# Scores on three PSUM banks, turned reciprocals on the banks of queries and keys

## The chip, the cores and the metric

The kernel runs on one NeuronCore of a Trainium2 chip. The metric is the device time of one execution in microseconds (us); smaller is better. Four engines compute: PE (the matrix engine), DVE (vector), ACT (scalar) and POOL. SP issues DMAs. Each engine runs its own instructions in the order in which they are written, and waits on semaphores for the others.

## The reference, cut to what matters

Four graph layers follow each other on x of shape (32, 256, 128), each with a residual and a layer norm. The change touches only the third, an attention with 4 heads of 32 features and a mask:

```python
qkv = h @ W
q, k, v = (qkv[0], qkv[1], qkv[2])
mask = jnp.where(adj == 0, -jnp.inf, 0.0)
scores = jnp.einsum('bhid,bhjd->bhij', q, k) / np.sqrt(HEAD_DIM) + mask
attn = jax.nn.softmax(scores, axis=-1)
out = jnp.einsum('bhij,bhjd->bhid', attn, v)
...
x = _layernorm(x + _L2_gnn_ref(x, L2_gnn_W, adj), axis=-1)
```

## The kernel before

Two graphs at a time make a pair t; there are T = 16 pairs. On each engine a function `attend(t, u, k)` holds one pass of the attention stage; it is called for t = 0 to 18, the middle ones in a hardware loop that is unrolled by two. A pass has eight slots, j = 0 to 7. A pair has eight score units: unit j covers two heads, one graph and 128 queries. In each slot every engine works on another unit, shifted by a lag (`S_LAG` 4, `EXP_LAG` 5, `TURN_LAG` 7, `AV_LAG` 9, `RC_COPY_LAG` 10, `OUT_LAG` 11), so a pass works on pairs t to t-3.

I name the steps by letters with the unit in brackets:

- **Q, K**: PE projects the queries (slot 1) and the keys (slot 2) of pair t into banks 0 and 1. ACT and DVE split each into a high and a low part (`spl`, lines 1063 and 792).
- **V**: in slot 6, PE projects the values of pair t-1 into bank 0, and ACT copies them out in slot 7 (line 1054). In PE's order V stands between the turn of unit 6 and the scores of unit 2.
- **S(j)**: PE computes two 128x256 score tiles (`bank<-stk`). DVE adds the mask and finds each row's bound (line 756), ACT takes the exponentials (line 1030).
- **T(j)**: PE turns (transposes) the exponentials into bank 5 or 6 (line 1367); DVE copies five of the eight units (line 774), ACT units 1, 4 and 6 (line 1040).
- **RC(b)**: for each graph b of a pair, POOL spreads the reciprocals of the row sums and PE turns them (line 1378) in slot 4 (b = 0) and slot 0 (b = 1). ACT copies the result to `att_out` (line 1046, "RC copy") in slot 5 (b = 0) and slot 1 (b = 1).
- **AV(b)**: right after RC(b), PE multiplies the turned exponentials with the values into bank 2 (`bank<-pts`), and DVE multiplies the result by the reciprocals (line 782).

PE's order within a pass is, from slot 4 on: S(0) T(5) RC(0) AV(0), S(1) T(6), V S(2) T(7), S(3) T(0), and in the next pass S(4) T(1) RC(1) AV(1), Q S(5) T(2), K S(6) T(3), S(7) T(4). ACT's order in slot 5 is: exponentials of unit 0, copy of T(6), RC copy of b = 0. Every matmul is issued through one helper, line 1133, so the tile names tell them apart.

Banks before: 0 for Q and V, 1 for K, 2 for AV, 3 and 4 for the scores in turn, 5 and 6 for the turns, 7 for RC alone. A semaphore counts what was read out of a bank: `mx` for scores, `rc_c` for RC copies, `v_c` for V, `q_hi`/`q_lo` and `k_hi`/`k_lo` for queries and keys.

Of the kernel before, what the change touches and what calls it, by code (L numbers as in the profile page):

```python
# [13 lines left out]
P = 128  # L14
# [8 lines left out]
def past(t, k):  # L23

    return not isinstance(t, int) or t >= k
# [16 lines left out]
def inside(t, total):  # L42

    return not isinstance(t, int) or 0 <= t < total
# [11 lines left out]
def cols(t, n):  # L56
    return slice(t * n, (t + 1) * n) if isinstance(t, int) else bass.ds(t * n, n)


def build_program(nc, x_tok, x_feat, adj, adj_t, w1_t, w2_t, cols1, cols2, wg0, bg0, wg1, bg1,  # L60
                  wih_t, whh_t, bih, bhh, w_qkv, w_lin_t, w_val_t, a, w_out_t, src, dst, edge_cols, out):
    B, N, D = x_tok.shape
# [4 lines left out]
    T = B // PAIR  # L67
    W = PAIR * N
# [6 lines left out]
    with ExitStack() as ctx:  # L75
# [6 lines left out]
        bank = [ctx.enter_context(nc.psum_tensor(f"bank{i}", [P, 512], F32)) for i in range(8)]  # L82
# [26 lines left out]
        ident = sb("ident", [P, P])  # L109
# [58 lines left out]
        with ExitStack() as second:  # L168
# [8 lines left out]
        att_out, stk, spl, pts = stage(("att_out", [P, TOK], F32), ("stk", [P, 2, 2, HEADS, 512], F32R),  # L177
                                       ("spl", [P, 2, 4, 512], F32R), ("pts", [P, 8, 512], F32))
# [52 lines left out]

        S_LAG, EXP_LAG, TURN_LAG, RC_LAG, AV_LAG, RC_COPY_LAG, OUT_LAG = 4, 5, 7, 6, 9, 10, 11
        ACT_TURNS = (1, 4, 6)

        def turned(j, by_act):

# [296 lines left out]
        def _(dve):  # L533
            n = 0
# [210 lines left out]
            def attend(t, u, k):  # L745
                for j in range(8):
                    w = unit(t, u, j, S_LAG, T)
                    if w:
                        t0, _, j0 = w
                        r = parts(j0)[2]  # L750
                        dve.wait_ge(s["s_done"], 8 * t0 + (j0 + 1))
                        if past(t0, 1):
                            dve.wait_ge(s["tp"], 8 * t0 + (j0 - 7))
                        dve.sem_inc(s["max_on"], 1)
                        for h in range(2):
                            ins = dve.tensor_tensor_reduce(pr(j0)[:, h * N:(h + 1) * N], bank[3 + j0 % 2][:, h * N:(h + 1) * N],  # L756
                                                           mbias[:, r, h, :], -1.0, -NEG, ALU.add, ALU.min,
                                                           den[:, j0, h:h + 1])
                        ins.then_inc(s["mx"], 1)
                    w = unit(t, u, j, RC_LAG, T)  # L760
                    if w and w[2] % 4 == 3:
                        t1, _, j1 = w
                        b = j1 // 4
                        dve.wait_ge(s["ex"], 8 * t1 + (j1 + 1))
                        if past(t1, 1):
                            dve.wait_ge(s["rc_b"], 2 * t1 + (b - 1))
                        dve.reciprocal(den[:, 4 * b:4 * b + 4, 4:6], den[:, 4 * b:4 * b + 4, 2:4]).then_inc(s["rc"], 1)
                    w = unit(t, u, j, TURN_LAG, T)
                    if w and w[2] not in ACT_TURNS:
                        t2, _, j2 = w  # L770
                        dve.wait_ge(s["tp"], 8 * t2 + (j2 + 1))
                        if past(t2, 1):
                            dve.wait_ge(s["av"], 2 * t2 + (j2 // 4 - 1))
                        dve.tensor_copy(pt(j2), bank[5 + j2 % 2][:, :]).then_inc(s["tp_d"], 1)  # L774
                    w = unit(t, u, j, OUT_LAG, T)
                    if w and w[2] % 4 == 3:
                        t3, _, j3 = w
                        b = j3 // 4
                        o = att_out[:, cols(t3, W)][:, b * N:(b + 1) * N]
                        dve.wait_ge(s["av"], 2 * t3 + (b + 1))  # L780
                        dve.wait_ge(s["rc_c"], 2 * t3 + (b + 1))
                        dve.tensor_tensor(o, bank[2][:, b * N:(b + 1) * N], o, ALU.mult).then_inc(s["av_c"], 1)
                    for at_j, pe_done, hi, lo, x, scale in ((Q_AT, "q_pe", "q_hi", "q_lo", 0, DH ** -0.5),
                                                            (K_AT, "k_pe", "k_hi", "k_lo", 1, 1.0)):
                        if j == at_j and inside(t, T):
                            dve.wait_ge(s[pe_done], t + 1)
                            dve.wait_ge(s[hi], t + 1)
                            if past(t, 2):
                                for g in range(2):
                                    dve.wait_ge(s[f"stk{g}{u}"], k * 96)  # L790
                                dve.wait_ge(s["al"], 4 * t - 4)
                            dve.scalar_tensor_tensor(spl[:, u, 2 * x + 1, :], bank[x][:, :], scale,  # L792
                                                     spl[:, u, 2 * x, :].bitcast(F32), ALU.mult, ALU.subtract)\
                                .then_inc(s[lo], 1)
# [87 lines left out]
        def _(act):  # L882
# [138 lines left out]
            def attend(t, u, k):  # L1021
                for j in range(8):
# [19 lines left out]
                    if w and w[2] % 4 == 3:  # L1042
                        t3, _, j3 = w
                        b = j3 // 4
                        act.wait_ge(s["rc_t"], 2 * t3 + (b + 1))
                        act.activation(att_out[:, cols(t3, W)][:, b * N:(b + 1) * N], bank[7][:, b * N:(b + 1) * N],  # L1046
                                       ACT.Copy).then_inc(s["rc_c"], 1)
                    old = older(t, u, k, 1, T)
                    if j == V_COPY_AT and old:
# [81 lines left out]
        def _(pe):  # L1131
# [181 lines left out]
            def attend(t, u, k):  # L1313
                for j in range(8):
                    for at_j, x, done in ((Q_AT, 0, "q_pe"), (K_AT, 1, "k_pe")):
                        if j == at_j and inside(t, T):
                            pe.wait_ge(s["xs_a"], t + 1)
                            if x == 0 and past(t, 2):
                                pe.wait_ge(s["v_c"], t - 1)
                            elif x == 0 and past(t, 1):  # L1320
                                for name in ("q_hi", "q_lo"):
                                    pe.wait_ge(s[name], t)
                            if x == 1 and past(t, 1):
                                for name in ("k_hi", "k_lo"):
                                    pe.wait_ge(s[name], t)
                            mm(bank[x][:, :], wqkv[:, x * D:(x + 1) * D], xs_r(u)).then_inc(s[done], 1)
# [3 lines left out]
                    if j == V_AT and old:  # L1330
                        tv, uv, _ = old
                        if inside(t, T):
                            for name in ("q_hi", "q_lo"):
                                pe.wait_ge(s[name], t + 1)
                        else:
                            pe.wait_ge(s["v_c"], tv)
                        for q in range(4):
                            ins = mm(bank[0][:, q * P:(q + 1) * P], xs_r(uv)[:, q * P:(q + 1) * P], wqkv[:, 2 * D:3 * D])
                        ins.then_inc(s["v_pe"], 1)
                    w = unit(t, u, j, S_LAG, T)  # L1340
                    if w:
                        t0, u0, j0 = w
                        k0 = (u - back_of(j, S_LAG)) // 2 + k
                        hp, b, r = parts(j0)
                        if j0 in (0, 2):
                            pe.wait_ge(s[f"stk{hp}{u0}"], k0 * 96 + 96)
                            pe.wait_ge(s["al"], 4 * t0 + (2 * hp + 2))
                        if j0 >= 2 or past(t0, 1):
                            pe.wait_ge(s["mx"], 8 * t0 + (j0 - 1))
                        o = bank[3 + j0 % 2]  # L1350
                        for h in range(2):
                            ins = mm(o[:, h * N:(h + 1) * N], stk[:, u0, 0, 2 * hp + h, b * N + r * P:b * N + (r + 1) * P],
                                     stk[:, u0, 1, 2 * hp + h, b * N:(b + 1) * N])
                        ins.then_inc(s["s_done"], 1)
# [16 lines left out]
                    if w and w[2] % 4 == 3:  # L1371
                        t3, u3, j3 = w
                        b = j3 // 4
                        pe.wait_ge(s["rc_b"], 2 * t3 + (b + 1))
                        if b or past(t3, 1):
                            pe.wait_ge(s["rc_c"], 2 * t3 + b)
                        for r in range(2):
                            ins = pe.transpose(bank[7][:, b * N + r * P:b * N + (r + 1) * P], rc_r(b, r), ident[:, :])
                        ins.then_inc(s["rc_t"], 1)
                        pe.wait_ge(s["tp_a"], N_ACT * t3 + turned(j3, True))  # L1380
                        pe.wait_ge(s["tp_d"], N_DVE * t3 + turned(j3, False))
                        if b == 0:
                            pe.wait_ge(s["v_c"], t3 + 1)
                        if b or past(t3, 1):
                            pe.wait_ge(s["av_c"], 2 * t3 + b)
                        for m in range(NB):
# [163 lines left out]
```

## Time and profile before

| what | value |
|---|---|
| time, median of 3 runs | 889.41 us (888.72 to 891.48) |
| time of the profiled execution | 889.68 us |
| its span, first to last instruction | 887.9 us |
| mean granted TensorE clock | 0.979 of full |
| busy: PE, weight loads, DVE, ACT, POOL | 818.8, 621.9, 665.2, 643.5, 180.8 us |
| attention stage (first to last score or output row) | about 541 to 742 us |

Busy times are sums over the whole span; a busy PE is not PE at its peak, because its matmuls are pipelined. The four layers have different limits, so only the stretch of the attention says what this change meets. In a timeline, a row gives its start, its duration and, in brackets, how long its engine had been idle before it and what released it.

### The profile page before, as it was taken

To read this page: it belongs to the slowest core of one execution; us is meant where nothing else is said; L and a number is where in the kernel's file an instruction comes from. 1 tells how busy PE (TensorE), PEld (TensorE's weight loads), DVE (VectorE), ACT (ScalarE), POOL (GpSimd) and SP (SyncE) were. 2 spreads that over 40 slices of the span, in tenths; PEclk is the share of its full clock that TensorE was granted. 3 is DMA by queue.
4 is the path that set the end of the run, shared out by engine and by line. 5 is a ranking of instruction groups with operands and counts; after the bars stand their busy time and mean duration, and the time that the engine had idled before them with its cause. 6 is when DMAs were issued, how large, how long until landed. Compare 5 with 4: busy or idle time off the path is not lost.

```text
span 887.9 us, 16683 instructions
## 1 busy us (share of the span) xinstructions
PE 818.8 (92%) x4798; PEld 621.9 (70%) x4798; DVE 665.2 (75%) x1631; ACT 643.5 (72%) x1470; POOL 180.8 (20%) x235
## 2 busy tenths in 40 slices
PE   7999998988899999999999696999999998999895
PEld 6665335988778779998777234766666674499895
DVE  5337796777598888778667985888888886666785
ACT  2555686555697876778555395999999997857697
POOL 1000000110000202000003905554445530115400
PEclk8999999999999999999999798999999999999999
DMA  3243001000000000000000006665556540000023
GB/s 96 84 132 145 0 1 47 1 1 0 25 1 1 3 21 1 1 1 1 1 1 0 0 1 143 144 133 117 118 130 142 121 92 1 1 1 2 13 85 96
DMA packets 37797, 42.26 MB, mean 48 GB/s; under 512 B 5360, under 2 KB 23920, under 8 KB 37232
## 3 DMA queue, kind: packets, MB, share of 16 engines
q1 hardware_dynamic: 36320, 41.17, 18.4%
q10 hardware_dynamic: 1296, 0.42, 0.2%
q8 instruction: 28, 0.46, 0.2%
q14 instruction: 25, 0.20, 0.1%
q0 software_dynamic: 128, 0.00, 0.0%
HBM read 12.21 MB, written 4.19 MB: 18 GB/s over the span
## 4 chain that ended last, share of the span: by engine, by line
PE 55%; DVE 17%; ACT 17%; issue 8%; ACTq 1%; DVEq 0%; DMA 0%; POOL 0%; SPq 0%; POOLq 0%
PE bank L1133 52%; ACT ring L1030 7%; DVE ring L687 2%; PE bank L1367 2%; ACT hl_hi L967 2%; DVE ring L722 1%; DVE hl_lo L732 1%; ACT y_hi L987 1%; DVE ring L756 1%; ACT spl L1063 1%; DVE hl_hi L730 1%; DVE pts L774 1%; ACT ring L948 1%; ACT att_out L1046 1%; DVE ring L710 1%
## 5 line engine op out<-in xcount | busy, mean ns | idle before, releaser
L1010 ACT ACTIVATE ring<-bank,bl 128x512 f32<-128x512 f32 (+1 forms) x252 | 154.4, 656 | 57.5 <-PE bank L1133 55.9
L1030 ACT ACTIVATE ring<-ring,den 128x256 f32<-128x256 f32 x256 | 127.4, 502 | 14.4 <-DVE den L756 14.2
L756 DVE CUSTOM_DVE_ANT_0 ring<-bank,mbias 128x256 f32<-128x256 f32 x256 | 96.2, 418 | 26.7 <-PE bank L1133 26.7
L1133 PE MATMUL bank<-hl_hi,w_hi 128*128 128x512 f32 (+1 forms) x252 | 93.7, 372 | 3.4 <-DVE hl_lo L732 3.4
L1133 PE MATMUL bank<-hl_hi,w_lo 128*128 128x512 f32 (+1 forms) x252 | 93.6, 371 | 0.0
L1133 PE MATMUL bank<-hl_lo,w_hi 128*128 128x512 f32 (+1 forms) x252 | 93.5, 371 | 0.0
L1367 PE MATMUL bank<-ident,ring 128*128 128x128 f32 x512 | 78.3, 276 | 4.6 <-DVE pts L774 1.8
L492 POOL CAST stk<-spl 32x1024 fp32r<-32x1024 f32 x64 | 66.2, 1035 | 79.9 <-DVE spl L792 70.1
L1133 PE MATMUL bank<-stk 128*128 128x256 f32 x256 | 72.3, 365 | 7.3 <-DVE den L756 6.1
L1133 PEld LDWEIGHTS bank<-stk 128*128 128x128 f32 x256 | 41.0, 191 | 36.3 <-DVE den L756 21.2
L1367 PEld LDWEIGHTS bank<-ident,ring 128*128 128x128 f32 x512 | 57.7, 141 | 11.7 <-DVE pts L774 7.3
L1133 PE MATMUL bank<-ring,cent 128*128 128x512 f32 x96 | 52.7, 634 | 12.0 <-DVE ring L742 8.9
L1133 PE MATMUL bank<-ring,w 128*128 128x512 f32 x128 | 59.3, 597 | 2.1 <-DVE O L626 1.2
L707 DVE TENSOR_TENSOR ring<-ring,CELL 128x512 f32<-128x512 f32 (+1 forms) x36 | 22.6, 627 | 45.9 <-ACT ring L1010 45.9
L1133 PEld LDWEIGHTS bank<-hl_hi,w_hi 128*128 128x128 f32 x252 | 47.8, 190 | 11.9 <-DVE hl_lo L732 4.3
L774 DVE COPY pts<-bank 128x512 f32<-128x512 f32 x80 | 54.1, 676 | 0.7 <-PE bank L1367 0.7
L461 POOL TENSOR_TENSOR hl_sum<-hl_hi,hl_lo 128x512 f32<-128x512 f32 x16 | 26.8, 1709 | 133.2 <-DVE hl_lo L732 133.2
L1133 PEld LDWEIGHTS bank<-hl_hi,w_lo 128*128 128x128 f32 x252 | 47.9, 190 | 7.8
L1133 PEld LDWEIGHTS bank<-hl_lo,w_hi 128*128 128x128 f32 x252 | 47.8, 190 | 7.6
L1133 PE MATMUL bank<-hs_hi,w_hi 128*128 128x512 f32 (+1 forms) x144 | 52.1, 362 | 0.2 <-DVE hs_lo L732 0.2
L1133 PE MATMUL bank<-hs_lo,w_hi 128*128 128x512 f32 (+1 forms) x144 | 52.0, 361 | 0.0
L1133 PE MATMUL bank<-hs_hi,w_lo 128*128 128x512 f32 (+1 forms) x144 | 51.9, 361 | 0.0
(217 smaller groups left out, 2112.8 us busy)
## 6 DMA issues: line engine op xcount, KB each, us to landing
stk<-spl SPq DMA_DIRECT2D x192, 128.0 KB, 2.4
ring<-in_x_tok SPq DMA_DIRECT2D x32, 128.0 KB, 2.2
X<-in_x_feat SPq DMA_DIRECT2D x4, 1024.0 KB, 7.8
out_x<-ring SPq DMA_DIRECT2D x32, 128.0 KB, 1.8
ring<-in_wih_t SPq DMA_DIRECT2D x4, 256.0 KB, 2.6
ring<-in_whh_t SPq DMA_DIRECT2D x4, 256.0 KB, 2.9
adjs<-in_adj SPq DMA_DIRECT2D x1, 256.0 KB, 2.9
adjt<-in_adj_t SPq DMA_DIRECT2D x1, 256.0 KB, 3.3
```

The lines of the kernel that those rows point to most:

```text
L461: pool.tensor_tensor(hl_sum[:, cols(c, W)], hi, lo, ALU.add).then_inc(s["hl_sum"], 1)
L492: pool.tensor_copy(stk[at_p, u1, :, h, :], spl[at_p, u1, q:w + 1:w - q, :].bitcast(F32))\
L687: dve.tensor_tensor(rows4(x), rows4(bank[4 * y + u2][:, :]), bgb[:, y].to_broadcast([P, 4, D]), ALU.add).then_inc(s[f"y{y}_copied"], 1)
L707: dve.tensor_tensor(ring[:, 10 + u, 0:width], fg, cell, ALU.mult).then_inc(s["prod"], 1)
L710: dve.tensor_tensor(cell, ig, gg, ALU.mult).then_inc(s["c_done"], 1)
L756: ins = dve.tensor_tensor_reduce(pr(j0)[:, h * N:(h + 1) * N], bank[3 + j0 % 2][:, h * N:(h + 1) * N], mbias[:, r, h, :], -1.0, -NEG, ALU. ...
L774: dve.tensor_copy(pt(j2), bank[5 + j2 % 2][:, :]).then_inc(s["tp_d"], 1)
L967: act.activation(pairs(hl_hi, t3, u3), z, ACT.Relu).then_inc(s["z1_copied"], 1)
L1010: act.activation(ring[:, 2 * gate + u, 0:width], bank[2 * gate + u][:, 0:width], ACT.Tanh if gate == 2 else ACT.Sigmoid, bias=bl[:, p - 1, ...
L1030: ins = act.activation(pr(j0)[:, h * N:(h + 1) * N], pr(j0)[:, h * N:(h + 1) * N], ACT.Exp, scale=-1.0, bias=den[:, j0, h:h + 1], accum_ou ...
L1133: return pe.matmul(o, l, r, start=first, stop=last)
L1367: ins = pe.transpose(bank[5 + j2 % 2][:, q * P:(q + 1) * P], pr(j2)[:, q * P:(q + 1) * P], ident[:, :])
```

## The change

The scores of a unit go to bank 3, 4 or 7 by a table, `S_BANK`. `S_BACK[j]` is how many units back the same bank was last used: 3, 3, 2, 2, 5, 3, 3, 3 for units 0 to 7 (before, 2 for all). PE's wait on `mx` ahead of S(j) looks that far back. Bank 7 is no longer free for RC, so RC(0) is turned into bank 0 and RC(1) into bank 1. This brings other waits: RC(0) now also waits until V of the same pair and the queries have been read out of bank 0, RC(1) until the keys have been read; V (for all but the first pair) waits for the RC copy of b = 0 of the pair before it; K, from pass 3 on, waits for the RC copy of b = 1. RC no longer waits for the RC copy before it.

```diff
+        S_BANK = {2: 3, 3: 4, 4: 7, 5: 3, 6: 4, 7: 7, 0: 3, 1: 4}
+        S_BACK = {j: next(n for n in range(1, 9) if S_BANK[(j - n) % 8] == S_BANK[j]) for j in range(8)}
...
-                            ins = dve.tensor_tensor_reduce(pr(j0)[:, h * N:(h + 1) * N], bank[3 + j0 % 2][:, h * N:(h + 1) * N],
+                            ins = dve.tensor_tensor_reduce(pr(j0)[:, h * N:(h + 1) * N], bank[S_BANK[j0]][:, h * N:(h + 1) * N],
...
-                        act.activation(att_out[:, cols(t3, W)][:, b * N:(b + 1) * N], bank[7][:, b * N:(b + 1) * N],
+                        act.activation(att_out[:, cols(t3, W)][:, b * N:(b + 1) * N], bank[b][:, b * N:(b + 1) * N],
...
+                            if x == 1 and past(t, 3):
+                                pe.wait_ge(s["rc_c"], 2 * t - 4)
...
                             pe.wait_ge(s["v_c"], tv)
+                        if past(tv, 1):
+                            pe.wait_ge(s["rc_c"], 2 * tv - 1)
                         for q in range(4):
...
-                        if j0 >= 2 or past(t0, 1):
-                            pe.wait_ge(s["mx"], 8 * t0 + (j0 - 1))
-                        o = bank[3 + j0 % 2]
+                        if j0 >= S_BACK[j0] or past(t0, 1):
+                            pe.wait_ge(s["mx"], 8 * t0 + (j0 - S_BACK[j0] + 1))
+                        o = bank[S_BANK[j0]]
...
-                        if b or past(t3, 1):
-                            pe.wait_ge(s["rc_c"], 2 * t3 + b)
+                        if b == 0:
+                            pe.wait_ge(s["v_c"], t3 + 1)
+                        if b or inside(t3 + 2, T):
+                            for name in (("q_hi", "q_lo"), ("k_hi", "k_lo"))[b]:
+                                pe.wait_ge(s[name], min(t3 + 3, T) if isinstance(t3, int) else t3 + 3)
                         for r in range(2):
-                            ins = pe.transpose(bank[7][:, b * N + r * P:b * N + (r + 1) * P], rc_r(b, r), ident[:, :])
+                            ins = pe.transpose(bank[b][:, b * N + r * P:b * N + (r + 1) * P], rc_r(b, r), ident[:, :])
                         ins.then_inc(s["rc_t"], 1)
...
-                        if b == 0:
-                            pe.wait_ge(s["v_c"], t3 + 1)
```

No engine's instructions change their order; only what they wait for does. On PE in the second pass of the loop's body, slots 5 and 6, the order before is this (the first two rows are S(1), the next four T(6) with its waits, the last two V; the waits stand in brackets):

```order
L1133 MATMUL bank<-stk 128x256 [waits mx]
L1133 MATMUL bank<-stk 128x256
L1358 REGISTER_ALU
L1363 REGISTER_ALU [waits ex]
L1367 MATMUL bank<-ident,ring 128x128 [waits tp_a]
L1367 MATMUL bank<-ident,ring 128x128 x3
L1133 MATMUL bank<-wqkv,ring 128x128 [waits q_lo,q_hi]
L1133 MATMUL bank<-wqkv,ring 128x128 x3
```

And this is the same place after the change:

```order
L1136 MATMUL bank<-stk 128x256 [waits mx]
L1136 MATMUL bank<-stk 128x256
L1365 REGISTER_ALU
L1370 REGISTER_ALU [waits ex]
L1374 MATMUL bank<-ident,ring 128x128 [waits tp_a]
L1374 MATMUL bank<-ident,ring 128x128 x3
L1343 REGISTER_ALU [waits q_lo,q_hi]
L1136 MATMUL bank<-wqkv,ring 128x128 [waits rc_c]
L1136 MATMUL bank<-wqkv,ring 128x128 x3
```

The place of V is the same, and its first matmul now waits on `rc_c`, the count of ACT's RC copies.

## Rows read from the trace of the kernel before

**Rows 1.** Stretches: us, then busy us (instructions) by engine, granted clock, DMA.

```profile
core 0: us, PE busy (x) PEld busy (x) DVE busy (x) ACT busy (x) POOL busy (x), PEclk, DMA share, GB/s
642.78:655.23 12.45, 11.81 (x98) 8.47 (x97) 10.72 (x44) 11.50 (x42) 6.25 (x9) 1.00 0.57 126
...
108.00:120.00 12.00, 10.36 (x23) 3.83 (x22) 9.93 (x20) 6.26 (x11) 0.86 (x1) 1.00 0.00 0
```

**Rows 2.** Waits over four periods, 616.17 to 665.97: sum, times, longest.

```profile
DVE ring L756 <- PE bank L1133: 6.9, 8, 1.2
...
PE bank L1133 <- DVE den L756: 1.7, 4, 0.4
```

**Rows 3.** Timeline from V: start, duration, engine, line, idle and releaser.

```profile
642.78 1.06 PE L1133 MATMUL bank<-wqkv,ring 128*128 128x128 f32 x8
...
643.59 0.49 PE L1133 MATMUL bank<-stk 128*128 128x256 f32 x2
...
644.36 0.42 DVE L756 CUSTOM_DVE_ANT_0 ring<-bank,mbias 128x256 f32<-128x256 f32 x1 [0.52 <-PE bank L1133]
...
645.06 0.69 DVE L774 COPY pts<-bank 128x512 f32<-128x512 f32 x1
645.19 0.30 PEld L1133 LDWEIGHTS bank<-stk 128*128 128x128 f32 x2 [0.24 <-DVE den L756]
...
645.80 0.42 PEld L1367 LDWEIGHTS bank<-ident,ring 128*128 128x128 f32 x4 [0.31 <-DVE pts L774]
...
647.61 1.12 PE L1133 MATMUL bank<-ring,wqkv 128*128 128x512 f32 x2
...
648.17 0.80 PE L1133 MATMUL bank<-stk 128*128 128x256 f32 x2
...
649.24 1.02 PE L1133 MATMUL bank<-ring,wqkv 128*128 128x512 f32 x2
649.25 0.42 DVE L756 CUSTOM_DVE_ANT_0 ring<-bank,mbias 128x256 f32<-128x256 f32 x1 [1.20 <-PE bank L1133]
649.40 0.37 ACT L1046 ACTIVATE att_out<-bank 128x256 f32 x1
```

**Rows 4.** Timeline, the rest of the same period to the next V.

```profile
649.70 0.80 PE L1133 MATMUL bank<-stk 128*128 128x256 f32 x2
...
651.22 0.41 DVE L756 CUSTOM_DVE_ANT_0 ring<-bank,mbias 128x256 f32<-128x256 f32 x1
...
652.04 0.51 PE L1133 MATMUL bank<-stk 128*128 128x256 f32 x2 [0.43 <-DVE den L756]
...
652.65 0.42 PEld L1367 LDWEIGHTS bank<-ident,ring 128*128 128x128 f32 x4 [0.31 <-DVE pts L774]
...
653.44 0.42 DVE L756 CUSTOM_DVE_ANT_0 ring<-bank,mbias 128x256 f32<-128x256 f32 x1
...
654.24 0.51 ACT L1030 ACTIVATE ring<-ring,den 128x256 f32<-128x256 f32 x1 [0.64 <-DVE den L756]
...
655.23 1.06 PE L1133 MATMUL bank<-wqkv,ring 128*128 128x128 f32 x8
655.24 0.49 ACT L1030 ACTIVATE ring<-ring,den 128x256 f32<-128x256 f32 x1
...
656.23 0.58 ACT L1040 ACTIVATE pts<-bank 128x512 f32<-128x512 f32 x1
...
656.70 0.37 ACT L1046 ACTIVATE att_out<-bank 128x256 f32 x1
```

**Rows 5.** Timeline: V and the RC copy of b = 0, pass 2.

```profile
555.71 1.06 PE L1133 MATMUL bank<-wqkv,ring 128*128 128x128 f32 x8
...
556.79 0.36 ACT L1046 ACTIVATE att_out<-bank 128x256 f32<-128x256 f32 x1
```

**Rows 6.** Timeline: the same two in pass 16, the last V.

```profile
728.54 1.06 PE L1133 MATMUL bank<-wqkv,ring 128*128 128x128 f32 x8
...
729.35 0.36 ACT L1046 ACTIVATE att_out<-bank 128x256 f32<-128x256 f32 x1
```

**Rows 7.** Timeline: PE waits for an ACT copy, pass 1.

```profile
547.43 0.58 ACT L1054 ACTIVATE ring<-bank 128x512 f32<-128x512 f32 x1
...
548.15 1.10 PE L1133 MATMUL bank<-ring,wqkv 128*128 128x512 f32 x2 [0.76 <-ACT ring L1054]
```

## The prediction

> **What bounds the kernel now.** The change touches only the attention stage, so I read the busy times of that stage first, then the waits there, and then followed one steady period row by row. From one V to the next is 12.45 us, in which PE is busy 11.81 us, ACT 11.50 and DVE 10.72, at a granted clock of 1.00 [rows 1]. No engine is full; the three hand work to each other in a ring. The waits name the partners: over four periods DVE idles 6.9 us for PE's scores, and PE 1.7 us for DVE's mask step, which frees a score bank [rows 2]. The second is what a third bank can remove, so the question is whether those waits lie on the ring that sets the 12.45 us.
>
> I followed the ring from V at 642.78. S(2) starts 0.81 us later, at 643.59, directly behind V. DVE stood idle for it 0.52 us and takes it at 644.36; its copy of T(7) follows at 645.06 and ends at 645.75. T(1) needs that copy, since both use bank 6: its weight load starts at 645.80, released by it. RC(1), AV(1), Q at 647.61 and S(5) at 648.17 follow without a gap of waiting. DVE has idled 1.20 us when it takes S(5) at 649.25 [rows 3]. From there DVE works without idling, over S(6) at 651.22, to S(7) at 653.44. ACT idles 0.64 us until that bound is there and starts exp(7) at 654.24; then come exp(0) at 655.24, the copy of T(6) at 656.23 and the RC copy at 656.70 [rows 4]. In the kernel before, that tail on ACT lies beside PE's V and does not close the ring.
>
> **The change, part by part.**
>
> *The third score bank.* Two waits in a period are for a bank that now is free earlier. S(4) is held until 645.19, 0.24 us of weight-load idling [rows 3], and S(0) until 652.04, 0.43 us of PE idling [rows 4]. S(4) will now look five units back and S(0) three, so both waits vanish. But behind each stands a turn that waits for DVE's copy: T(1) is released at 645.80 [rows 3], T(5) at 652.65 [rows 4], and both idled another 0.31 us for it after the scores had gone. PE gets to those turns sooner and waits longer. DVE takes S(4) and S(0) only after other work that it has in front of them. So I price the third bank at 0. If nothing hid it, the gain would be 0.24 + 0.43 = 0.67 us a period; that is the bound below zero. S(2) and S(3) still look two back, and neither idles for it.
>
> The Trainium skill has a rule that speaks for the change: "Perfetto Trace Analysis", section "Optimization Strategy", takes a gap that repeats over a stretch of the kernel as a possible sign that SBUF or PSUM is short for the next tile. The repeating gaps are in the rows, and by that rule the kernel would come out 15 x 0.67 = 10 us faster from the bank alone. The rows behind the gaps, the turns' own waits, say it gets none of that, and I go by the rows.
>
> *V waits for the RC copy.* RC(0) is now turned into bank 0, and V goes into the same bank. V starts at 655.23; the RC copy of that pass starts at 656.70 and takes 0.37 us, so it ends at 657.07 [rows 4]. V cannot start before. From the end of an ACT copy to a matmul that waited for it the trace shows 548.15 - (547.43 + 0.58) = 0.14 us [rows 7]. V would start at 657.21, or 1.98 us late. Queued behind V on PE are S(2), T(7), S(3) and all the rest, and S(2) has no slack at all, since DVE already idles 0.52 us for it [rows 3]. Nothing covers the wait.
>
> Does it come back in full each period? The new ring is: V to S(7) on DVE, 653.44 - 642.78 = 10.66 us [rows 3, 4]; S(7) to exp(7), 0.80; exp(7) to exp(0), 1.00; exp(0) to the copy of T(6), 0.99; to the RC copy, 0.47; its 0.37 and the 0.14 of release. The sum is 14.43 us, against 12.45: again 1.98 more. The piece of 10.66 us holds only if each step in it stays tied as now. Those on PE from V to T(1) and to S(5) are tied by PE's order and by the one DVE copy; those on DVE from S(5) to S(7) are DVE's own work back to back. ACT is not late anywhere in it: exp(2) would wait for DVE's bound of S(2), ready 0.77 + 0.80 us after S(2) starts, that is about 2.4 us after V. Three such units at 0.99 us each and two copies at 0.47 then run without a wait and reach the RC copy of b = 1 at 2.4 + 3.0 + 0.9 = 6.3 us after V, where it is 649.40 - 642.78 = 6.62 now [rows 3, 4].
>
> *K waits for the RC copy of b = 1.* Now K starts at 649.24, and that RC copy runs from 649.40 to 649.77 [rows 3]. Released 0.14 us later, at 649.91, K would be 0.67 us late; with ACT ahead by 0.3 us as just worked out, 0.35. What is late next is S(6), now at 649.70 and done for DVE about 0.8 us later, 650.5; DVE takes it only at 651.22 [rows 4]. The slack is 0.7 us, so K costs 0, and 0.67 us is the bound above.
>
> *RC's own waits.* RC(0) now waits for the queries' two reads, RC(1) for the keys'; in PE's order they come a whole group of scores and turns after those reads. RC(0)'s wait on V was there before, a few instructions later. Price 0, covered by the turn that waits for DVE in front of each RC [rows 3, 4]; without that cover the most it could be is 0.1 us.
>
> **The sum.** V waits in passes 2 to 16, 15 times. In pass 2, V starts at 555.71 and the RC copy at 556.79 for 0.36: 556.79 + 0.36 + 0.14 - 555.71 = 1.58 us [rows 5]. In pass 16 it is 729.35 + 0.36 + 0.14 - 728.54 = 1.31 us [rows 6]. The 13 between cost 1.98 each, 25.7 us. Together 1.6 + 25.7 + 1.3 = 28.6 us. The profiled execution took 889.68 us with a span of 887.9, and lies 0.3 us from the median of 889.41. I expect a span near 916.5 and a median of 889.4 + 28.6 = 918.0 us.
>
> **The rivals.**
>
> *K's wait is on the ring too.* If S(6) matters more than I think, up to 0.67 us in each of 13 periods is added: 8.7 us, 926.7 us. For it: K is in front of S(6) and T(3), and T(3)'s copy releases T(5). Against it: the 0.7 us of slack. Chance 0.10.
>
> *The third bank pays after all, beside V's wait.* If T(1) and T(5) come free earlier in the new rhythm, 0.67 us in 15 passes comes back, 10 us: 908.0 us. For it: PE idles for `mx` in every period now [rows 2]. Against it: DVE's copies of T(7) and T(3) stand behind S(2) and S(6), whose place the bank doesn't move. Chance 0.10.
>
> *Faster: V's wait is hidden and the bank pays.* It needs the RC copy to end 1.98 us sooner against V. ACT could only do that if exp(7) came sooner, because the third bank lets DVE run ahead: DVE's two waits for scores are 0.52 and 1.20 us in a period [rows 3]. If the bank removed both, 1.72 us, the V wait would shrink to 0.26, and the period would be near 12.45 + 0.26 - 0.67 = 12.04, 6 us less in all: about 883 us. It decides from 1.98 us on. Against it: S(2) is late behind V, not for its bank, and S(5) late behind AV(1) and Q. Chance 0.03. That the waits only cancel, with no change of time, gets 0.02.
>
> *The clock falls.* PE would stand still about 2 us in every 14.4, a busy share of 11.81 / 14.43 = 0.82. In the stretch from 108 to 120 us PE is busy 10.36 of 12 us, 0.86, at a granted clock of 1.00, the 2.4 GHz level [rows 1]. That is the nearest row, and slightly busier. If the clock fell to 1.2 GHz throughout, PE's 11.81 us would take up to 23.6, 9 us more in each of 13 periods, some 1035 us; falling now and then, some tens of microseconds. The Trainium skill speaks of this danger: "TensorE: Matmul & The Clock Gate", section "A second HAM failure mode: psum-queue depth-cycling", tells of a kernel whose PE idles briefly between groups of matmuls as it cycles through PSUM, and whose clock then swings. The trace of the attention stage, where PE already idles in each period, shows no such swing: 1.00. Chance 0.05.
>
> **How the numbers follow.** My forecast has 0.70: the V wait in full and nothing else, with its own range of 914 to 922 us (0.14 us of release more or less and a first and last pass that differ). With the first two rivals 0.90 lies from 908 to 927. Small differences from no change, 0.3%, are about what a measurement of this kernel can tell. Faster by more than that: 0.03; within: 0.02; slower: 0.95.
>
> **What the profile would show.** A PE wait in front of V in each pass, released by ACT's RC copy, of about 2 us; V from 14.3 to 14.5 us apart; ACT's copy of T(6) and RC copy back to back ahead of each V; no PE wait on DVE's mask step for S(4) and S(0), with the waits for DVE's copies longer instead, near 0.5 us each; K waiting for ACT some 0.3 us without moving DVE; clock 1.00. I would be wrong if V's wait were shorter than 1.5 us, if the V-to-V time held beside a wait of 2 us, or if other passes than 2 to 16 changed.

## The result and the profile after

The changed kernel takes 923.0 us (median of 4 runs, 920.65 to 925.7), the kernel before 890.44 us beside it. The ratio is 1.038, with a 95% interval of 1.036 to 1.040: slower. The forecast was 918.0 us, with a range of 908 to 927. The profiled execution has a span of 921.1 us, 33.2 us more than before.

The engines do the same work as before; what grew is the span around it. This is part 1 of the page of the changed kernel: busy us, share of the span, instructions.

```profile
span 921.1 us, 16733 instructions
...
PE 820.7 (89%) x4798; PEld 626.7 (68%) x4798; DVE 666.4 (72%) x1631; ACT 646.7 (70%) x1470; POOL 180.7 (20%) x235
```

The waits of three periods of the changed kernel, from the V at 644.51 to the one at 689.04, answer to [rows 2], which covers four. The columns are again the sum, the number and the longest in us.

```profile
DVE ring L759 <- PE bank L1136: 12.2, 6, 3.3
...
ACT ring L1033 <- DVE den L759: 8.9, 10, 2.3
...
PE bank L1136 <- ACT att_out L1049: 5.7, 5, 1.7
...
PE bank L1374 <- DVE pts L777: 1.9, 5, 0.5
```

Two waits of PE on ACT's copy of the turned reciprocals are new: V's, 1.7 us three times, and K's, 0.27 us twice here (in other periods it is 0.34). DVE now idles 4.1 us a period for PE's scores, against 1.7 before [rows 2]. PE's wait on DVE's mask step is gone from PE's list, and the one on DVE's turned copies has grown in its place.

One period of the changed kernel, answering to [rows 3] and [rows 4]:

```profile
644.10 0.36 ACT L1049 ACTIVATE att_out<-bank 128x256 f32 x1
...
644.51 1.16 PE L1136 MATMUL bank<-wqkv,ring 128*128 128x128 f32 x8 [1.72 <-ACT att_out L1049]
...
645.43 0.48 PE L1136 MATMUL bank<-stk 128*128 128x256 f32 x2
...
646.19 0.42 DVE L759 CUSTOM_DVE_ANT_0 ring<-bank,mbias 128x256 f32<-128x256 f32 x1 [2.50 <-PE bank L1136]
...
646.78 0.48 PE L1136 MATMUL bank<-stk 128*128 128x256 f32 x2
...
647.63 0.42 PEld L1374 LDWEIGHTS bank<-ident,ring 128*128 128x128 f32 x4 [0.57 <-DVE pts L777]
...
651.08 0.42 DVE L759 CUSTOM_DVE_ANT_0 ring<-bank,mbias 128x256 f32<-128x256 f32 x1 [1.21 <-PE bank L1136]
...
651.50 1.12 PE L1136 MATMUL bank<-ring,wqkv 128*128 128x512 f32 x2 [0.27 <-ACT att_out L1049]
...
652.06 0.80 PE L1136 MATMUL bank<-stk 128*128 128x256 f32 x2
...
653.14 0.42 DVE L759 CUSTOM_DVE_ANT_0 ring<-bank,mbias 128x256 f32<-128x256 f32 x1
...
656.17 0.51 ACT L1033 ACTIVATE ring<-ring,den 128x256 f32<-128x256 f32 x1 [0.64 <-DVE den L759]
...
658.63 0.37 ACT L1049 ACTIVATE att_out<-bank 128x256 f32 x1
```

V starts when the RC copy ends, at 644.46, plus 0.05 us. Everything behind it follows as in the old ring: S(2), DVE's bound of it with 2.50 us of idling where it had 0.52, the release of T(1) by DVE's copy, S(5), and at the far end exp(7) and the next RC copy at 658.63. S(4) at 646.78 starts without a wait now, and T(1) behind it waits longer, 0.57 us in place of 0.31 [rows 3].

The periods are not all alike, and here is what I had not forecast as the likeliest. These are stretches from V to V of the changed kernel: us, busy us (instructions) by engine, the granted clock, DMA share, GB/s. The last row holds 13 periods together.

```profile
644.51:659.05 14.54, 11.81 (x97) 8.48 (x97) 10.81 (x43) 11.81 (x41) 6.23 (x9) 1.00 0.49 109
659.05:674.51 15.46, 13.22 (x97) 10.08 (x97) 10.72 (x43) 11.84 (x41) 6.22 (x9) 0.89 0.46 101
...
555.24:749.25 194.01, 159.97 (x1249) 118.10 (x1249) 140.20 (x559) 153.07 (x521) 81.62 (x119) 0.96 0.48 107
```

Eight of the 13 periods take 14.49 to 14.63 us at a clock of 1.00. Five take 15.45 to 15.56 us at 0.89, that is, with part of the period at the 1.2 GHz level. The low part begins at V or while it runs. This is the V that opens the period from 584.26 to 599.82, one of the five:

```profile
584.26 1.99 PE L1136 MATMUL bank<-wqkv,ring 128*128 128x128 f32 x8 [1.72 <-ACT att_out L1049]
```

The same eight matmuls take 1.16 us in the period shown above. The granted clock is 1.00 in the 1.72 us before this V, 0.57 on average in the 4.00 us from it, and 1.00 in the remaining 11.56 us. The same 13 periods of the kernel before:

```profile
555.71:717.48 161.77, 153.46 (x1250) 110.21 (x1249) 139.16 (x559) 149.49 (x520) 80.72 (x118) 1.00 0.57 127
```

The 33.2 us of span come apart as follows. The 13 periods are 194.01 - 161.77 = 32.2 us longer: 13 x 2.13 = 27.7 us from a clean period of 14.57 us against 12.44, and 5 x 0.92 = 4.6 us from the lower clock. The last period, 749.25 to 761.71, is 12.46 us against 11.06, so 1.4 us more. The first, from V of pair 0 (at 540.24, before at 542.84) to V of pair 1, is 15.00 us against 12.87, so 2.1 us more; not all of that is V's wait, which is 1.42 us there, for the same period also takes 13.29 us in e2_early_copy below, where V doesn't wait. The stretch ahead of V of pair 0 is 2.6 us shorter; the change doesn't reach it, and its clock merely was higher in this execution (0.83 from 530 us on, before 0.73). Behind the last V both kernels take 159.4 us. 32.2 + 1.4 + 2.1 - 2.6 = 33.1.

### The profile page after: what moved, and what is told of

It is laid out like the page before. It is cut to its first block, busy times and chain, and to the rows that moved or that the text cites. A ratio compares the mean times of both kernels' runs of the same rounds, so it can differ in the third digit from the quotient of the medians.

```text
span 921.1 us, 16733 instructions
## 1 busy us (share of the span) xinstructions
PE 820.7 (89%) x4798; PEld 626.7 (68%) x4798; DVE 666.4 (72%) x1631; ACT 646.7 (70%) x1470; POOL 180.7 (20%) x235
## 4 chain that ended last, share of the span: by engine, by line
PE 58%; DVE 19%; ACT 11%; issue 9%; DVEq 1%; SPq 1%; DMA 1%; ACTq 0%
PE bank L1136 54%; PE bank L1374 3%; ACT ring L1033 2%; DVE ring L690 2%; DVE ring L759 2%; ACT hl_hi L970 2%; DVE ring L725 1%; DVE hl_lo L735 1%; DVE pts L777 1%; ACT y_hi L990 1%; DVE hl_hi L733 1%; DVE spl L795 1%; ACT att_out L1049 1%; ACT ring L951 1%; SPq L396 1%
## 5 line engine op out<-in xcount | busy, mean ns | idle before, releaser
L1374 PE MATMUL bank<-ident,ring 128*128 128x128 f32 x512 | 81.5, 284 | 12.2 <-DVE pts L777 12.2
L1136 PE MATMUL bank<-stk 128*128 128x256 f32 x256 | 74.8, 376 | 1.6 <-DMA stk<-spl 1.6
L1374 PEld LDWEIGHTS bank<-ident,ring 128*128 128x128 f32 x512 | 60.8, 146 | 18.2 <-DVE pts L777 11.7
L1136 PEld LDWEIGHTS bank<-stk 128*128 128x128 f32 x256 | 43.9, 205 | 23.2 <-DVE den L759 10.8
```

The costliest lines, as they stand in the source:

```text
L1136: return pe.matmul(o, l, r, start=first, stop=last)
L1374: ins = pe.transpose(bank[5 + j2 % 2][:, q * P:(q + 1) * P], pr(j2)[:, q * P:(q + 1) * P], ident[:, :])
```

## The experiments

"Before" below is the kernel before in runs on the same chip, between 888.7 and 889.5 us.

### Does V's wait alone make the loss? e1_v_wait_only

```diff
                             pe.wait_ge(s["v_c"], tv)
+                        if past(tv, 1):
+                            pe.wait_ge(s["rc_c"], 2 * tv - 1)
                         for q in range(4):
```

> The kernel before with one wait added: V, for every pair but the first, waits for ACT's copy of the turned reciprocals of graph 0 of the pair before. Banks stay as they were (scores on two, reciprocals on bank 7). My theory: this wait alone makes the whole loss, so it takes as long as the changed kernel, about 33 us over before (V to V 14.5 us, and the granted clock falls in a few periods as it did there). Rival, that the other new waits or the bank rotation carry a part: clearly less than +33 us, for instance +25.

It takes 921.0 us, a ratio of 1.037 (1.035 to 1.038). With every bank where it was, one wait slows the kernel by 32 us, nearly the whole loss. Three periods of its trace:

```profile
598.95:613.38 14.43, 12.08 (x96) 8.50 (x96) 10.72 (x43) 11.72 (x41) 6.23 (x9) 1.00 0.49 109
613.38:627.81 14.43, 12.09 (x96) 8.51 (x96) 10.72 (x43) 11.81 (x41) 6.23 (x9) 1.00 0.49 109
627.81:643.27 15.46, 13.23 (x96) 10.09 (x96) 10.72 (x43) 11.83 (x41) 6.23 (x9) 0.89 0.46 101
```

A clean period is 14.43 us, the sum that the prediction made for the new ring. In 4 of the 13 the clock falls here too. The changed kernel's clean periods are 0.14 us longer than these, which leaves a small part for something else.

### Is it K's wait? e4_k_wait_only

```diff
                             pe.wait_ge(s["xs_a"], t + 1)
+                            if x == 1 and past(t, 3):
+                                pe.wait_ge(s["rc_c"], 2 * t - 4)
```

> The kernel before with the other wait alone: K, from pass 3 on, waits for ACT's copy of the turned reciprocals of graph 1. My theory: 0.7 us of slack in front of the scores of unit 6 hide it, time of before within 0.3%. Rival: it is on the ring, up to 0.67 us in each of 13 periods, 8.7 us or 1% slower.

It takes 892.4 us, a ratio of 1.004 (1.003 to 1.005): neither the expected zero nor the rival's 8.7 us, but 3.7 us. The period is 12.72 us, 0.27 more than before, in place of 0 or 0.67. The rows of one K:

```profile
648.41 0.37 ACT L1046 ACTIVATE att_out<-bank 128x256 f32 x1
...
648.83 1.13 PE L1133 MATMUL bank<-ring,wqkv 128*128 128x512 f32 x2 [0.42 <-ACT att_out L1046]
649.39 0.81 PE L1133 MATMUL bank<-stk 128*128 128x256 f32 x2
649.62 0.69 DVE L792 SCALAR_TENSOR_TENSOR spl<-bank,spl 128x512 fp32r<-128x512 f32 x1
650.48 0.43 DVE L756 CUSTOM_DVE_ANT_0 ring<-bank,mbias 128x256 f32<-128x256 f32 x1 [0.17 <-issue]
```

K is released 0.05 us after the copy's end. S(6) starts at 649.39, and DVE takes it only 1.09 us later, though its row lasts 0.81. DVE's work before it (line 792) began at 649.62. Where S(6) is not late, DVE goes from that work to S(6) in 0.60 us, start to start, as in e1_v_wait_only; so it was ready at about 650.2. K's wait therefore reaches DVE and costs a quarter of a microsecond.

In the changed kernel K waits 0.27 or 0.34 us, and S(6) goes to DVE at 653.14, again 1.08 us after its start at 652.06. What that costs shows in the rows of a period, each counted from its V. DVE takes S(5) 6.57 us behind V both in e1_v_wait_only and in the changed kernel, and S(6) 8.54 us behind it in the first, 8.63 in the second, or 8.72 where K waits 0.34. The rows of e1_v_wait_only, to be held against those of the changed kernel above:

```profile
598.95 1.16 PE L1133 MATMUL bank<-wqkv,ring 128*128 128x128 f32 x8 [1.73 <-ACT att_out L1046]
...
605.52 0.42 DVE L756 CUSTOM_DVE_ANT_0 ring<-bank,mbias 128x256 f32<-128x256 f32 x1 [1.21 <-PE bank L1133]
...
606.89 0.68 DVE L792 SCALAR_TENSOR_TENSOR spl<-bank,spl 128x512 fp32r<-128x512 f32 x1
...
607.49 0.42 DVE L756 CUSTOM_DVE_ANT_0 ring<-bank,mbias 128x256 f32<-128x256 f32 x1
```

Every later row keeps that distance of 0.1 to 0.2 us up to the next V. So the difference enters at K and S(6), and the third score bank leaves no trace in it. I did not remove K's wait from the changed kernel alone.

### Is the third bank worth anything? e2_early_copy and e5_early_two_banks

ACT's RC copy moves one slot earlier and to the front of it (`RC_COPY_LAG` 9, the block ahead of the exponentials):

```diff
+                    w = unit(t, u, j, RC_COPY_LAG, T)
+                    if w and w[2] % 4 == 3:
...
+                        act.activation(att_out[:, cols(t3, W)][:, b * N:(b + 1) * N], bank[b][:, b * N:(b + 1) * N],
+                                       ACT.Copy).then_inc(s["rc_c"], 1)
                     w = unit(t, u, j, EXP_LAG, T)
```

> The changed kernel with ACT's copy of the turned reciprocals put one slot earlier and ahead of the exponentials of that slot, into the 0.64 us in which ACT idles. V's new wait should then be met when PE reaches it. My theory: the third score bank is worth nothing, so the time is that of the kernel before within 0.3% (V to V 12.4 to 12.5 us). Rival, that the third bank pays 0.67 us a period: about 10 us faster than before. Rival, that K's or the reciprocals' waits cost by themselves: 4 to 9 us slower than before.

It takes 888.9 us, a ratio of 1.000 (0.999 to 1.001). The new waits are all still in the code, and the third bank too; with the copy in ACT's gap neither V nor K waits for it in any pass:

```profile
662.84 0.39 ACT L1031 ACTIVATE att_out<-bank 128x256 f32 x1
663.43 0.51 ACT L1040 ACTIVATE ring<-ring,den 128x256 f32<-128x256 f32 x1 [0.21 <-DVE den L759]
...
664.42 1.06 PE L1136 MATMUL bank<-wqkv,ring 128*128 128x128 f32 x8
```

Its steady periods are 12.43 to 12.45 us. PE's wait on DVE's mask step is gone, as in the changed kernel; instead it idles 4.6 us in four periods for DVE's turned copies. The control has the same early copy on the two old score banks and bank 7:

> The kernel before (two score banks, reciprocals on bank 7) with ACT's copy of the turned reciprocals one slot earlier and ahead of the exponentials, as in e2_early_copy. Against that run it leaves out only the third score bank. Theory: the bank is worth nothing and the early copy neither, time of before within 0.3%, V to V 12.45 us. Rival: the copy's new place costs or gives something that the third bank cancelled in e2_early_copy, so this one differs from before by 0.5% or more.

It takes 889.0 us, a ratio of 1.000 (0.999 to 1.001). So the third score bank gives nothing in this order of PE's work, and neither does the place of the copy by itself.

### Are the long periods the clock? e3_fill_gap, e8_changed_again and e9_fill_again

```diff
                         if past(tv, 1):
+                            for _ in range(6):
+                                mm(bank[2][:, N:N + P], ident[:, :], ident[:, :])
                             pe.wait_ge(s["rc_c"], 2 * tv - 1)
```

The added matmuls write to a half of bank 2 that nobody reads at that time.

> The changed kernel with six unneeded 128x128 matmuls of the identity with itself ahead of V's wait, about 1.2 us of work in the 1.7 us in which PE idles there, into the half of bank 2 that nothing reads at that time. Theory: the periods of 15.5 us in the changed kernel are those in which the granted clock falls to the 1.2 GHz level after PE idled for V. With less idling the clock stays at 2.4 GHz, all periods are 14.5 to 14.6 us, and the kernel is 4 to 5 us faster than the changed one, +28 us over before. Rival, that the long periods come from something else and the clock only goes along: same time as the changed kernel, +33 us, or more for the added work.

Its V still waits, 0.38 us in place of 1.72, and all its 13 periods from V to V are 14.43 to 14.62 us at a clock of 1.00; from first to last they take 4.7 us less than in the changed kernel. But the whole kernel takes 921.8 us, a ratio of 1.036 (1.035 to 1.038), and not the 4 to 5 us less than 923.0 that I had expected. In this profile the attention stage began 2.3 us later and the part behind it took 1.5 us more than in the changed kernel's. So both kernels ran again side by side:

> The changed kernel once more, beside the next one on the same chip: 921 to 925 us, some periods from V to V of 15.5 us at a lower granted clock.

> The same kernel as e3_fill_gap (the changed one with six unneeded matmuls in V's gap, output unchanged), now beside the changed one. Its attention stretch was 4.7 us shorter, with no period at a lower clock, but its whole time was hardly less, and the clock was lower in other stages instead. Theory: those other stages differ by chance from run to run, so over the rounds it is 2 to 5 us faster than the changed kernel. Rival: no difference on the whole.

The changed kernel takes 921.4 us, a ratio of 1.038 (1.035 to 1.041), the filled one 919.9 us, 1.035 (1.033 to 1.037). The intervals overlap, so on the whole time a gain of 1 to 2 us is likely and not shown. On the stretch it is plain: this time the changed kernel's profile has three periods of about 15.46 us, no longer five, and its stretch is 2.0 us shorter for it. The filled one has none:

```profile
556.00:740.00 184.00, 166.34 (x1361) 124.48 (x1360) 136.59 (x543) 148.17 (x504) 78.86 (x115) 1.00 0.49 109
```

So work in the gap in front of V keeps the clock up, and without it the clock falls in some periods; how often differs from one execution to the next, and the runs of the changed kernel are spread over 5 us here and 7 us in e8_changed_again. The fill shortens the gap and makes PE busier over the whole period at once, and no run parts the two.

### A better use of the same bank: e11_turns_early_only

By the ring of [rows 3], T(1) waits for DVE's copy of T(7) because both use bank 6; in the same way T(5) waits for the copy of T(3). The bank that RC gives up can cut both links: T(1) and T(5) go to bank 7. The edit starts from e2_early_copy:

```diff
-        S_BANK = {2: 3, 3: 4, 4: 7, 5: 3, 6: 4, 7: 7, 0: 3, 1: 4}
+        S_BANK = {j: 3 + j % 2 for j in range(8)}
+        T_BANK = {0: 5, 1: 7, 2: 5, 3: 6, 4: 5, 5: 7, 6: 5, 7: 6}
+        T_BACK = {j: next(n for n in range(1, 9) if T_BANK[(j - n) % 8] == T_BANK[j]) for j in range(8)}
...
-                        if j2 >= 2 or past(t2, 1):
-                            jb = (j2 - 2) % 8
-                            tb = t2 - (j2 < 2)
+                        n2 = T_BACK[j2]
+                        if j2 >= n2 or past(t2, 1):
+                            jb = (j2 - n2) % 8
+                            tb = t2 - (j2 < n2)
```

> e2_early_copy with the third bank given to the turns in place of the scores, Q and V in their old places. Theory, by which the ring runs through DVE's copy of T(7) into T(1): with T(1) on its own bank that link is cut and the kernel is 3 to 6 us faster than before, where the third score bank gave 0. Rival: the link is replaced at once by the exponentials that T(1) also waits for, within 0.3% of before.

It takes 882.3 us against 889.5, a ratio of 0.993 (0.991 to 0.994): faster by 7 us, and faster than both kernels. Waits in about four of its periods, 616 to 665.6:

```profile
DVE ring L761 <- PE bank L1138: 5.6, 8, 1.1
...
ACT ring L1042 <- DVE den L761: 2.5, 8, 0.4
PE bank L1138 <- DVE den L761: 1.8, 4, 0.5
```

PE's wait for the turned copies has left the list, and the period is 12.1 to 12.2 us. From V of pair 1 to the last V it takes 168.1 us, before 172.8, so 4.7 us less; the rest of the 7 us lies outside these periods, and I have not placed it. The wait on the score bank is there as before [rows 2], 1.8 us; what it costs in this ring no run shows.

### The order on PE: e7_two_banks_qv_behind, e6_early_qv_behind and e10_turns_three_banks

DVE idles for S(2) and S(5), and both stand behind a projection on PE. Here Q and V are issued behind the scores of their slot. The edit moves two blocks of code and changes no line in them:

```diff
-                    for at_j, x, done in ((Q_AT, 0, "q_pe"), (K_AT, 1, "k_pe")):
+                    for at_j, x, done in ((K_AT, 1, "k_pe"),):
...
+                    for at_j, x, done in ((Q_AT, 0, "q_pe"),):
...
+                    if j == V_AT and old:
                     w = unit(t, u, j, TURN_LAG, T)
```

> The kernel before with Q and V put behind the scores of their slot on PE, and nothing else: two score banks, reciprocals on bank 7, the copy in its old place. It leaves out of e6_early_qv_behind the third score bank and the early copy. Theory: the gain of 6 us there comes mostly from the order, with a part from the third bank now that the scores follow closer on each other; this one is 2 to 4 us faster than before. Rival: the bank and the copy still give nothing, and it is 6 us faster too.

On the kernel before, 886.7 us, a ratio of 0.997 (0.996 to 0.998): 2.8 us faster, as expected.

> e2_early_copy (three score banks, early copy of the turned reciprocals) with Q and V put behind the scores of their slot on PE in place of ahead of them. DVE then gets S(2) and S(5) sooner, the two scores for which it idles 0.52 and 1.20 us in a period. Theory: the ring goes through Q and V, so the period falls to about 11.9 us and the kernel is 7 us faster than before, near 881 us. Rival: S(2) and S(5) then wait for their bank or ACT becomes the bound (11.3 us of work in a period), and the gain is under 3 us.

With the early copy and the third score bank, 883.3 us, 0.993 (0.991 to 0.995): 6 us faster, between the 7 expected and the rival's 3. The period is 12.05 to 12.23 us, where I had expected 11.9. It is 0.24 us less than in e7_two_banks_qv_behind (12.29 to 12.47), so behind another ring the same third score bank may be worth something; the early copy was changed with it, and the two were not parted in this order.

> e6_early_qv_behind with the free bank 7 given to the turns in place of the scores: turns rotate over 5, 6 and 7 so that T(1) and T(5) no longer wait for the copy of the turn two before, scores on 3 and 4 again. In e6_early_qv_behind PE idles 0.8 us a period for that copy (T(5)). Theory: the turns are where a third bank pays; period under 12 us, 3 us or more faster than e6_early_qv_behind. Rival: scores back on two banks wait for DVE's mask step, and it is no faster than e6_early_qv_behind.

It takes 882.4 us, 0.992 (0.991 to 0.994): 1 us less than e6_early_qv_behind, not 3, and no less than e11_turns_early_only. The order and the turns' bank do not add up: once T(1) and T(5) have their own bank, moving Q and V brings nothing more that the times show. What sets the last 12.1 us I have not settled.

## Why the prediction came out as it did

**The direction and the main mechanism were right.** V's wait on the RC copy slows every period by about 2 us, since S(2) behind it has no slack. e1_v_wait_only shows it alone at 32 us, clock falls included, and e2_early_copy, in which the wait is in the code and covered, shows none of it.

**The size of V's wait was right, its parts less so.** The clean period with V's wait alone is 14.43 us, as summed. The release took 0.05 us, not the 0.14 read from [rows 7]; but V to S(2) took 0.92 us, not 0.81, as V's weight load no longer runs ahead of the wait: it starts with V, at 644.51, where before it started 0.1 us ahead. The two errors cancel, and that is luck. In the last pass 1.31 was forecast and 1.4 came; in the first 1.58, and 2.1 came, of which V's own idling is 1.42.

**The third score bank at 0 was right.** e2_early_copy and e5_early_two_banks take the same time, and after the change PE's weight load waits longer at T(1), 0.57 us in place of 0.31. None of the 10 us that the gaps in front of S(4) and S(0) seemed to promise came.

**K's wait at 0 was wrong.** The step that failed is "the slack is 0.7 us". I took S(6) as done for DVE at the end of its row, 0.8 us from its start. The hand-over takes 1.08 us after a projection, and the row for that stood in [rows 3]: S(5) starts at 648.17 and DVE, idle, takes it at 649.25. With it the slack is 651.22 - 649.70 - 1.08 = 0.44 us.

Two more readings in that term were off. One is in how late S(6) comes. With K's wait alone it starts 7.61 us behind V in place of 6.92 (before), so 0.69 us late: K itself is 0.59 late, and the 0.1 us that its weight load used to run ahead is lost too. 0.69 - 0.44 = 0.25 us, and 0.27 were measured. In the changed kernel S(6) is 0.53 us later than in e1_v_wait_only, and 0.53 - 0.44 = 0.09, as its rows show. The other is ACT's lead: its RC copy of b = 1 was to come 6.3 us behind V and came 6.58 or 6.66, hardly ahead of the 6.62 before, because its rows from exp(2) on take 4.1 or 4.2 us and not 3.9, and exp(2) starts at 2.5, not 2.4.

K's wait costs 0.27 us alone, and in the changed kernel, by the difference to e1_v_wait_only, 0.14 us in each of 13 periods, 1.8 us together.

**The clock was a rival at 0.05, and it came true in part, at a price far below the one given.** Falls now and then were put at some tens of microseconds. I compared the new busy share of PE with the nearest stretch, 0.82 against 0.86 at a clock of 1.00 [rows 1], and took that as enough. It was not: in five of 13 periods the clock fell for a part, 0.92 us each, 4.6 us in all. The mean share of a stretch did not show that V's gap, 1.7 us in one piece with shorter waits near it, is the place where it falls. The Trainium skill's "TensorE: Matmul & The Clock Gate", section "A second HAM failure mode: psum-queue depth-cycling", which was named beside that rival, tells of a clock that swings between its two levels when PE idles briefly as it goes through PSUM; here the trace agrees, with 0.89 in those periods and 1.00 in the others.

**The sum.** 28.6 us were forecast. K's wait adds 1.8, the clock 4.6 and the first and last pass 0.6. That is 35.6 us; the 2.6 us by which the stretch ahead of the attention was shorter in this profile bring it to 33.0, and 33.2 were measured. V's wait, the mechanism that carries most of the loss, held, and the time lies in the range of 908 to 927. But the case that had 0.70, V's wait and nothing else, was given 914 to 922 us, and 923.0 lies just above it: K's wait and the clock, both put at nothing in the sum, are what is missing, the clock the larger. The upper end of the wider range, 927, is K's wait at its full price. That wait came at a fifth of it, and the clock, for which the range had no room of its own, took up what was left: that the time lies inside is in part luck.

## What to carry to other kernels

A PSUM bank isn't free because its reader is done with it now: ask who reads it last, where that read stands in the reader's order, and what is queued behind the writer that now waits for it. Before giving a spare bank to the step that waits most visibly, follow the ring and find the wait that comes right behind that one: here the turns' bank gave 7 us, of which the rows place 4.7 in the attention's periods, and the scores' bank none. When a new wait opens a gap in PE, add the clock to its price, and measure hand-over between engines from start to start where the reader was idle, never from the length of a row.

## What the hardware showed that I had not expected

The granted clock fell to its lower level in some periods and not in others of the same shape: five, three and, with V's wait alone, four of 13. Before each fall PE had idled 1.7 us in front of V, as it had before each V where the clock held; with six small matmuls in that gap it idled 0.38 us, and the clock did not fall in these periods in either of two profiles. A period with a fall was 0.92 us longer.

The time from the start of a score to DVE's start on it was 0.77 us when V stood ahead (643.59 to 644.36 [rows 3]), and 1.08 us when Q or K did (648.17 to 649.25 [rows 3]; 652.06 to 653.14 in the changed kernel). The score's own row is longer there too, 0.80 us against 0.49.
